# A feed-forward chain in fp32: two 512x512 matrices on both halves of an activation, as seven block products

### What is the reference?

```python
# x: (8, 128, 512); every matrix is 512x512 or is put together to one
x = x + (x @ W0[adapter].T) @ Wd.T + bias0            # Wd with block scales
c = x @ W1.T + bias1 + 0.5 * (x @ lora_A[label]) @ lora_B.T
base = einsum('bsi,oi->bso', c, W_org)
q = einsum('bi,ki->bk', c.mean(axis=1), Wq)
coeffs = softmax(einsum('bk,ek->be', q, lora_keys) / sqrt(128))
h = einsum('bsi,eir->bser', c, lora_down)               # "down": 512 -> 8*64
delta = einsum('be,bser,ero->bso', coeffs, h, lora_up)  # "up":   8*64 -> 512
out = x + base + delta
```

### Which lines change?

D0, D1, G0 and G1 are one product of the stacked matrix [down; W_org] with [c of half 0, c of half 1]. It is done as a product of 2x2 blocks with seven block products (P1 to P7, in the order P1, P2, P6, P5, P3, P7, P4) and fifteen sums: four of weight blocks (S), four of activation blocks (T), seven of products. One block product is four output tiles of two k tiles, three passes each. The bias and the eviction of c now go to plain fp32 buffers, and the blocks and their sums are split to hi and lo from there. The sums of weights, of activations and of products for down's output stand on VectorE. For the output, x1 and P7 are added in SBUF by accumulating DMAs that GpSimd issues, P4 stays in the PSUM banks that U0 goes on adding to, and half 1 takes its sum from SBUF. P1 runs between F1 and L1, the other six behind C1, and U0 and U1 follow. The diff is cut to its core.

```diff
@@ -89,9 +89,12 @@
 
     MISC = 3
     banks_of = {("F", 0): [5, 6, 7, 4], ("C", 0): [5, 6, 7, 5], ("F", 1): [6, 7, 5, 6],
-                ("C", 1): [7, 5, 6, 7], ("D", 0): [5, 6, 7, MISC], ("D", 1): [5, 6, 7, 5]}
-    group_no = {(*g, m): KT * n + m for n, g in enumerate(banks_of) for m in range(KT)}
+                ("C", 1): [7, 5, 6, 7]}
+    C_ORDER = [[0, 1, 2, 3], [2, 0, 3, 1]]
+    group_no = {(kind, h, m): KT * n + (C_ORDER[h].index(m) if kind == "C" else m)
+                for n, (kind, h) in enumerate(banks_of) for m in range(KT)}
...
+    LOWER, UPPER = [0, 1, 2, 4], [5, 6, 7, MISC]
+    PRODUCTS = ["P1", "P2", "P6", "P5", "P3", "P7", "P4"]
+    product_banks = {"P1": LOWER, "P2": LOWER, "P6": UPPER, "P5": LOWER, "P3": UPPER, "P7": LOWER, "P4": UPPER}
...
+    out_tiles = [[(m, UPPER[m], 0, HB) for m in range(KT)],
+                 [(m, LOWER[m], 0, HB) for m in range(KT - 1)]
+                 + [(KT - 1, LOWER[-1], 0, HB // 2), (KT - 1, UPPER[0], HB // 2, HB)]]
...
+        c_raw = [sb(f"c_raw{h}", [P, KT, TOK]) for h in range(HALVES)]
+        h_of = [y_pair, c_pair]
...
+        up0, up1 = (staged[chunk_no["up", 0, c] % STAGES] for c in range(CHUNKS))
+        a21, a22 = (staged[chunk_no["worg", 0, c] % STAGES] for c in range(CHUNKS))
+        a11, a12 = (staged[chunk_no["down", 0, c] % STAGES] for c in range(CHUNKS))
+        s1, s2 = (staged[chunk_no["w0", B - 1, c] % STAGES] for c in range(CHUNKS))
+        s3, s4 = a11, a12
+        raw_weights = {"P1": a11, "P2": a12, "P6": s2, "P5": s1, "P7": s3, "P4": a22, "P3": s4}
+        weights_of = {"P1": half_of(down_pair, 0), "P2": half_of(down_pair, 1), "P6": half_of(worg_pair, 0),
+                      "P5": half_of(worg_pair, 1), "P7": half_of(down_pair, 0),
+                      "P4": (x_parts[:, 0, :, :], x_parts[:, 1, :, :]),
+                      "P3": half_of(w1_pair, 0)}
+        acts_of = {"P1": half_of(c_pair, 0), "P2": half_of(c_pair, 1), "P6": half_of(y_pair, 0),
+                   "P5": half_of(y_pair, 1), "P7": half_of(x1_pair, 0), "P3": half_of(c_pair, 0),
+                   "P4": half_of(x1_pair, 1)}
+        b11, b21, b12, b22 = (half for raw in c_raw for half in (raw[:, 0:CK, :], raw[:, CK:KT, :]))
+        t1, t3, t4 = b11, b12, b21
+        act_tiles = {"P1": [b11[:, k, :] for k in range(CK)], "P2": [b21[:, k, :] for k in range(CK)],
+                     "P3": [b22[:, k, :] for k in range(CK)], "P5": [t1[:, k, :] for k in range(CK)],
+                     "P6": [y_tok[k][:, :] for k in range(CK)], "P7": [t3[:, k, :] for k in range(CK)],
+                     "P4": [t4[:, k, :] for k in range(CK)]}
...
+        p1_sb = in_slots(up0, up1)
+        v_sb, d0_sb, w_sb = p1_sb, in_slots(s1, s2), in_slots(a22, a12)
+        d1_sb, p7_sb = [c_raw[1][:, m, :] for m in range(KT)], in_slots(a21, a11)
+        total = [v_sb, w_sb]
...
+            for h, tile_ready in enumerate((w_ready, d1_ready)):
+                for m in range(KT):
+                    pool.wait_ge(tile_ready, m + 1)
+                    pool.dma_start(by_batch(total[h][m]), half_x1(h, m), accum_op=ALU.add).then_inc(added[h][m], 16)
+            for m in range(KT):
+                pool.wait_ge(p7_copied, m + 1)
+                for h in range(HALVES):
+                    pool.wait_ge(added[h][m], 16)
+                    pool.dma_start(total[h][m], p7_sb[m], accum_op=ALU.add).then_inc(added[h][m], 16)
...
-            def split_c(h, m):
+            def raw_c(h, m):
                 g = group_no["C", h, m]
-                if m == 0:
+                if raw_at[h, m] == 1:
                     act.wait_ge(small_in["bias1"], 16)
                 act.wait_ge(group_done, g + 1)
-                nc.scalar.activation(c_of[h][0][:, m, :], bank[group_bank[g]][:, :], ACT.Identity,
-                                     bias=bias1_sb[:, m:m + 1]).then_inc(c_hi, 1)
+                nc.scalar.activation(c_raw[h][:, m, :], bank[group_bank[g]][:, :], ACT.Identity,
+                                     bias=bias1_sb[:, m:m + 1]).then_inc(c_raw_ready, 1)
+            def round_acts(product, k):
+                if product in t_of:
+                    act.wait_ge(t_summed, summed_at[t_of[product], k])
+                else:
+                    act.wait_ge(c_raw_ready, raw_at[{"P1": (0, k), "P2": (0, CK + k), "P3": (1, CK + k)}[product]])
+                if product in ("P7", "P4"):
+                    act.wait_ge(group_done, GROUPS)
+                if product == "P3":
+                    act.wait_ge(product_done, products_to["P1"] + KT)
+                nc.scalar.activation(acts_of[product][0][:, k, :], act_tiles[product][k], ACT.Copy).then_inc(acts_hi, 1)
+            def round_weights(product):
+                if product in ("P1", "P2", "P4"):
+                    n = {"P1": chunk_no["down", 0, 0], "P2": chunk_no["down", 0, 1], "P4": chunk_no["worg", 0, 1]}[product]
+                    act.wait_ge(stage_in[n % STAGES], 16 * (n // STAGES + 1))
+                else:
+                    act.wait_ge(s_summed, {"P5": 1, "P6": 2, "P7": 3, "P3": 4}[product])
+                if product == "P1":
+                    act.wait_ge(a_done, CHUNKS * B)
+                if product == "P7":
+                    act.wait_ge(product_done, products_to["P1"] + KT)
+                if product == "P3":
+                    act.wait_ge(group_done, GROUPS)
+                nc.scalar.activation(weights_of[product][0], by_k(raw_weights[product][:, :]), ACT.Copy)\
+                    .then_inc(product_hi, 1)
+            def split_up(c):
+                n = chunk_no["up", 0, c]
+                act.wait_ge(stage_in[n % STAGES], 16 * (n // STAGES + 1))
+                act.wait_ge(group_done, group_no["F", 1, KT - 1] + 1)
+                nc.scalar.activation(wd_pair[0][:, c * CK:(c + 1) * CK, :], by_k(staged[n % STAGES][:, :]), ACT.Copy)\
+                    .then_inc(up_hi, 1)
+            def copy_p1(m):
+                act.wait_ge(product_done, products_to["P1"] + m + 1)
+                act.wait_ge(up_lo, CHUNKS)
+                nc.scalar.activation(p1_sb[m], bank[LOWER[m]][:, :], ACT.Copy).then_inc(p1_copied, 1)
+            def copy_p7(m):
+                act.wait_ge(product_done, products_to["P7"] + m + 1)
+                nc.scalar.activation(p7_sb[m], bank[LOWER[m]][:, :], ACT.Copy).then_inc(p7_copied, 1)
 
...
-            split_c(0, 1)
-            split_c(0, 2)
+            raw_c(0, 1)
+            round_acts("P1", 0)
+            round_acts("P1", 1)
+            raw_c(0, 2)
+            round_acts("P2", 0)
             copy_y(7)
             split_y(7)
-            split_c(0, 3)
-            split_weight("worg", 0, 0)
+            raw_c(0, 3)
+            round_weights("P1")
+            round_acts("P2", 1)
+            round_weights("P2")
             split_lora_a(1)
-            split_weight("worg", 0, 1)
+            split_x1(1, 0)
+            round_weights("P6")
+            split_x1(1, 1)
+            round_weights("P5")
+            split_x1(1, 2)
+            split_x1(1, 3)
+            for c in range(CHUNKS):
+                split_up(c)
+            round_weights("P7")
+            split_ax(1)
+            raw_c(1, 2)
+            round_weights("P4")
+            copy_p1(0)
+            copy_p1(1)
+            raw_c(1, 0)
+            copy_p1(2)
+            copy_p1(3)
+            round_acts("P6", 0)
+            round_acts("P5", 0)
+            raw_c(1, 3)
+            raw_c(1, 1)
+            round_acts("P6", 1)
+            round_acts("P5", 1)
+            round_acts("P7", 0)
+            exponentials()
+            round_weights("P3")
+            round_acts("P7", 1)
+            round_acts("P3", 0)
+            round_acts("P3", 1)
+            split_h(0, 0)
+            split_h(0, 1)
+            round_acts("P4", 0)
+            round_acts("P4", 1)
+            split_h(0, 2)
+            split_h(0, 3)
             for m in range(KT):
-                split_x1(1, m)
-            for c in range(CHUNKS):
-                split_weight("down", 0, c)
-            for c in range(CHUNKS):
-                split_weight("up", 0, c)
-            split_ax(1)
-            for m in range(KT):
-                split_c(1, m)
-            exponentials()
-            for h in range(HALVES):
-                for t in range(KT):
-                    split_h(h, t)
+                split_h(1, m)
+                copy_p7(m)
...
+            def sum_of_c(h, m):
                 g = group_no["C", h, m]
-                dve.wait_ge(c_hi, KT * h + m + 1)
-                c_ps = bank[group_bank[g]]
-                nc.vector.scalar_tensor_tensor(c_of[h][1][:, m, :], c_ps[:, :], bias1_sb[:, m:m + 1],
-                                               f32(c_of[h][0][:, m, :]), ALU.add, ALU.subtract).then_inc(c_lo, 1)
+                dve.wait_ge(c_raw_ready, raw_at[h, m])
                 batches = slice(HB * h, HB * (h + 1))
```

(287 more changed lines are left out.)

23 lines of the change are left out of this document (6 added, 17 removed).

### Where does the old version spend its time?

One profiled execution on the slowest core, in us unless ns is written; L12 is line 12 of the kernel. 1 busy time (PEld: TensorE's weight loads), 2 busy tenths in 40 slices (PEclk: granted clock), 3 DMA queues, 4 the chain that ended last, 5 costly groups with the idle time before them and its releaser, 6 DMA issues.

```text
span 157.1 us, 2111 instructions
## 1 busy us (share of the span) xinstructions
PE 151.0 (96%) x788; PEld 126.2 (80%) x788; DVE 77.3 (49%) x137; ACT 56.9 (36%) x108; POOL 8.6 (5%) x24
## 2 busy tenths in 40 slices
PE   5899999999799999999999999999999999999992
PEld 2299998799588887888889788778888888889892
DVE  1001999699896972966940354428343423000321
ACT  2001397795679524533901513035443100000000
POOL 2000001135132000000000000000000000000000
PEclk9999999999999999999999999999999999999999
DMA  3899999999948000000000000000000042200224
GB/s 70 264 358 421 406 403 403 403 397 392 333 154 279 10 4 0 0 0 0 0 0 4 0 0 0 0 0 4 0 0 0 0 131 69 67 4 0 67 67 134
DMA packets 10074, 19.03 MB, mean 121 GB/s; under 512 B 1360, under 2 KB 5456, under 8 KB 10064
## 3 DMA queue, kind: packets, MB, share of 16 engines
q1 hardware_dynamic: 8992, 17.57, 30.9%
q0 software_dynamic: 496, 1.05, 1.9%
q10 hardware_dynamic: 576, 0.27, 0.8%
HBM read 16.79 MB, written 2.10 MB: 120 GB/s over the span
## 4 chain that ended last, share of the span: by engine, by line
PE 73%; DMA 10%; POOLq 6%; issue 5%; SPq 4%; ACT 1%; DVE 0%; ACTq 0%
PE bank L696 22%; PE bank L698 22%; PE bank L697 22%; POOLq L294 6%; DMA staged<-w 6%; DMA lora_a_sb<-lora_a 4%; PE bank L805 2%; SPq L252 2%; PE bank L728 1%; PE bank L819 1%; SPq L257 1%; PE bank L744 1%; PE bank L858 1%; SPq L247 0%; ACT y_tok L345 0%
## 5 line engine op out<-in xcount | busy, mean ns | idle before, releaser
L615 DVE TENSOR_TENSOR x<-bank,x 128x512 f32<-128x512 f32 (+1 forms) x9 | 5.7, 633 | 25.4 <-PE bank L698 25.4
L696 PE MATMUL bank<-y_hi,wd_hi 128*128 128x256 f32 (+1 forms) x48 | 15.6, 325 | 0.0
L697 PE MATMUL bank<-y_lo,wd_hi 128*128 128x256 f32 (+1 forms) x48 | 15.3, 318 | 0.0
L698 PE MATMUL bank<-y_hi,wd_lo 128*128 128x256 f32 (+1 forms) x48 | 15.3, 318 | 0.0
L486 DVE TENSOR_TENSOR y_lo<-bank,y_hi 128x512 fp32r<-128x512 f32 x8 | 5.5, 688 | 17.1 <-ACT y_hi L355 17.1
L728 PEld LDWEIGHTS bank<-x,staged 128*128 128x128 f32 x96 | 10.9, 192 | 2.6 <-issue 2.6
L696 PE MATMUL bank<-x1s_hi,w_hi 128*128 128x512 f32 x32 | 12.6, 393 | 0.0
L697 PE MATMUL bank<-x1s_lo,w_hi 128*128 128x512 f32 x32 | 12.5, 391 | 0.0
L698 PE MATMUL bank<-x1s_hi,w_lo 128*128 128x512 f32 x32 | 12.5, 390 | 0.0
L728 PE MATMUL bank<-x,staged 128*128 128x128 f32 x96 | 11.4, 277 | 0.7 <-DMA staged<-w 0.7
L696 PEld LDWEIGHTS bank<-y_hi,wd_hi 128*128 128x128 f32 x48 | 9.1, 190 | 1.3 <-DVE y_lo L486 0.7
(11 more groups left out here) (116 smaller groups left out, 346.9 us busy)
## 6 DMA issues: line engine op xcount, KB each, us to landing
staged<-w SPq DMA_DIRECT2D x18, 512.0 KB, 8.8
x<-xT SPq DMA_DIRECT2D x7, 256.0 KB, 7.2
out<-x SPq DMA_DIRECT2D x7, 256.0 KB, 2.6
staged<-wd SPq DMA_DIRECT2D x2, 512.0 KB, 9.6
staged<-worg SPq DMA_DIRECT2D x2, 512.0 KB, 9.3
staged<-down SPq DMA_DIRECT2D x2, 512.0 KB, 9.2
staged<-up SPq DMA_DIRECT2D x2, 512.0 KB, 4.6
lora_a_sb<-lora_a POOLq DMA_DIRECT2D x8, 64.0 KB, 5.1
```

The lines of the kernel that those rows point to most:

```text
L615: nc.vector.tensor_tensor(x1_tile, by_batch(bank[at][:, :])[:, b0:b1, :], x1_tile, ALU.add)\
L696: nc.tensor.matmul(acc, s_hi, m_hi, start=first, stop=False)
L697: nc.tensor.matmul(acc, s_hi, m_lo, start=False, stop=False)
L698: return nc.tensor.matmul(acc, s_lo, m_hi, start=False, stop=last)
```

### How long did it take before?

| | us |
|---|---|
| median of 3 runs | 157.65 (157.4 to 157.77) |
| profiled execution, its own time | 158.77 |
| its span on the core | 157.1 |
| TensorE busy | 151.0 (96%) |
| weight loads busy (beside the matmuls) | 126.2 (80%) |
| VectorE busy | 77.3 (49%) |
| ScalarE busy | 56.9 (36%) |
| GpSimd busy | 8.6 (5%) |

### What did the forecast say?

The prediction took TensorE to bound the kernel where the change acts: 157.65 us, less 5.4 for eight triples, plus 1.4 of stalls, so 153.6 us, range 151.9 to 156.6.

### Faster or slower?

Faster: a run takes 3.5% less time than it did.

| | before | after |
|---|---|---|
| median, us | 157.71 (157.4 to 157.78, 4 runs) | 152.12 (151.88 to 152.2, 4 runs) |
| profiled execution, its own time | 158.77 | 152.18 |
| its span | 157.1 | 150.5 |
| TensorE busy, instructions | 151.0, 788 | 145.3, 752 |
| VectorE busy | 77.3 | 102.1 |

The ratio is 0.965 (95% interval 0.963 to 0.966): 5.6 us less.

What follows compares the result with a forecast made beforehand.

Steps and rivals of the forecast that it cites:

- Eight triples (three passes of 512 columns each) at 0.68 us go, 5.4 us, all on the path to the end.: TensorE's down and W_org products: 64 triples of passes become 56, saving 5.4 us, all on the path to the end.
- VectorE's added work mostly hides.: VectorE, 64 to 155 us: some 29 us of added sums and splits mostly hide, as it was idle most of that time.
- 1.4 us of TensorE stalls where P1 takes the place of G0.: Between F1 and L1: split of ax ends at 84.6 us, wanted at 83.4; 1.4 us of stalls there and in block products.
- its own terms, 64 us, 14.5, 4.9 and the split's 0.84: VectorE's list before C1: from 64 us, 14.5 us of work, four weight splits (4.9 us), then the split of ax.
- The accumulating DMAs end before the last sums need them.: Output sums: sixteen 256 KB DMAs from about 115 us, even at 2.6 us one after the other, end before the last sums.
- the bad case: At the end: slow, serial accumulating DMAs hold up the last output sums, about 162 us; slower overall was given 0.13.
- The strongest way to the other side: Last output sums wait for SBUF accumulation at the slower DMA rate, one after another: about 162 us; slower overall given 0.13.

### Why was the prediction right, and where its sum was off?

The main cause of the result is the count of TensorE's passes. The seven block products need 56 triples of passes over 512 columns where down and W_org on both halves needed 64; from the end of F1 (the product ahead of the change's first one) to the last matmul TensorE is busy without a visible gap at full clock in both kernels, 81.34 us before and 75.77 after. With the 24 passes of the first block product (P1) done twice, and all else of the change in place, the kernel took 157.51 us, within 0.3% of the time of before. With 24 passes left out of the kernel before, and nothing of the change in it, it took 152.39 us against 152.12 of the changed one, and the stretch 75.90 us. In both directions the time follows the passes.

Point by point:

- **Eight triples (three passes of 512 columns each) at 0.68 us go, 5.4 us, all on the path to the end.** Right: putting them back lengthened the stretch by 5.40 us. A further 0.13 us that the forecast didn't count came from the halved last tile of G1: 24 passes of 256 columns, 0.12 us apart, cost more than twelve of 512, 0.227 apart. The Trainium skill, page "TensorE: Matmul & The Clock Gate", section "Back-to-back issue gap", has N / 2.4 + 2.5 ns for the isolated warm gap, about 216 ns at 512 columns, and about 131 ns as the sustained figure. This trace shows 227 ns sustained, so for this kernel the first figure is near and the second does not hold.
- **VectorE's added work mostly hides.** Right, and nearly all of it hid: VectorE was busy 52.1 us in that stretch against 29.2, and TensorE lost under 0.1 us to it. Over the whole run the added work was 24.8 us, where the forecast had some 29.
- **1.4 us of TensorE stalls where P1 takes the place of G0.** This is the term that was mis-sized: the stall was 0.08 us. The place was rightly named, VectorE's split of ax (the result of lora_A) that C1's first tile needs, and it holds with nothing to spare: the split ended at 81.76 us and its pass began at 81.86, where the forecast had 84.6 and 83.4. Counted from F1's end (72.67 us before, 71.73 after), the split came after 10.0 us instead of 11.9, and was wanted after 10.1 instead of 10.7. The 1.9 us are three things. Half of them comes from adding up durations: between 62.6 and 81.8 us VectorE has 23 instructions in a row, and 18 of them start 0.08 us before the one ahead is over (1.22 lasts, 1.14 from start to start; 0.68 and 0.60), 1.45 us in all, less 0.4 us of small gaps. Another 0.5 us is that this list began 9.1 us ahead of F1's end and not 8.7. The last 0.4 us lies in the sum itself: its own terms, 64 us, 14.5, 4.9 and the split's 0.84, give 84.2 and not 84.6. And 83.4 was 0.6 us too late, since F1's end, P1's 5.44 us and the 4.66 us from L1's first pass to C1's LoRA pass in the kernel before give 82.8. The Trainium skill, page "Perfetto Trace Analysis", section "Optimizing Scalar/DVE Operations", says that the write-acknowledgement half of a profiled instruction's overhead overlaps with the next instruction. The trace agrees that there is such an overlap, of 0.08 us; it doesn't show what share of the overhead that is. That there was no margin was measured: with one further split of 1.14 us moved ahead of it TensorE lost 1.16 us more there, and the kernel took 153.27 us, 1.15 more.
- **The accumulating DMAs end before the last sums need them.** The outcome came true, but by luck: the forecast's sum doesn't give it. It took them to run from 115 us, at 2.6 us each one after the other, as a plain store takes. Sixteen of these end at 156.6 us, behind the last sums and behind the forecast of 153.6 itself, and at 5.1 us each at 196.6, not near the 162 us that it named as the bad case. Measured, they began at 111.2 us, and the fifteenth landed at 142.1: 2.1 us each, and the sixteenth some 1.6 us later. A single one landed only 9.5 to 10.8 us after its issue, but they overlap. Had they taken 2.6 us each from 111.2 us on, the last would have landed at 152.8, past the last matmul, and the kernel would have been several us slower (an estimate from these numbers). Eight more of them took 16.7 us and lengthened the span by 14.3, so the leg had some 2.4 us to spare. It is the second limit of this kernel, close behind TensorE. With the sixteen sums on VectorE and none of these DMAs the stretch was 75.82 us: as they stand they cost nothing.
- **The strongest way to the other side**, the last sums waiting for the DMAs, did happen in the small: the sums of half 0 waited for DMAs up to 142.1 us, where TensorE's last pass for them had started at 136.4. Nothing came of it, since half 1's products were still being made until 147.5 us.

The result, 152.12 us, lies 1.5 us under the forecast of 153.6: 1.3 for the stall that didn't come and 0.13 for the tile.

What stays open is small: on a chip where the times scattered by 2 us, the variant with the sums on VectorE could not be told from the changed kernel by its times (152.93, 151.89 to 153.97); its stretch from F1's end to the last matmul, 75.82 us, says that they are the same.

### What carries over to other kernels?

Where one engine is busy without a gap, a change is worth the work that it takes off that engine, however much it adds to the others, as long as each added chain arrives in time; so find for every added chain the one instruction that needs it, and compare the two in time. Sum an engine's list by the steps from start to start, not by durations: over some twenty instructions the 0.08 us each came to 1.45 us, where nothing was to spare. Look for a short hold in the steps from start to start too: a list of waits that had none hid one of 0.08 us, and the gap of 0.1 us between split and pass was not slack but the time from the one's end to the other's start. Multiply out a chain of transfers (count times price, from its start) before calling it hidden. And compare two traces from a point behind the start-up, since that part alone moved by up to 3.8 us between executions (F1 ended between 71.59 and 75.41 us), with waits that no edit had put there.

### What did the hardware show beyond that?

- Accumulating DMAs within SBUF stream slowly. In 125 to 130 us they kept the 16 DMA engines fully busy (share 1.26) at 153 GB/s as counted, where the loads in the first third of the same kernel ran at about 400 GB/s. x1, in runs of 512 bytes, cost 2.1 us for 256 KB when eight were added. The DMAs that add the block product P7, in rows of 2 KB, released the sums of half 0, two for each sum, at 132.43, 135.44, 138.21 and 142.11 us: six in 9.7 us, 1.6 us each. That the length of the runs makes the difference is likely and was not tried by itself.
- They disturb VectorE and TensorE by nothing that can be seen: VectorE's 128x512 sums took 0.69 us amid that traffic and 0.68 without it, and TensorE's passes of 512 columns were 0.227 us apart in both. The Trainium skill, page "SBUF — State Buffer", section "Terms", says that DMA uses SBUF ports separate from those of the engines; the trace agrees, by these numbers.
- With x1 added twice, TensorE waited 3.56 us near the end for the first sum, which frees the bank of its last twelve passes, and the passes after it came at the lower clock level (1.2 GHz): the granted clock was 0.59 over 150 to 160 us, and passes of 256 columns were 0.21 us apart instead of 0.12.

```profile
152.53 0.58 PE L984 MATMUL bank<-c_hi,wd_hi 128*128 128x256 f32 x1 [3.56 <-DVE staged L857]
152.91 0.41 PE L985 MATMUL bank<-c_lo,wd_hi 128*128 128x256 f32 x1
153.12 0.41 PE L986 MATMUL bank<-c_hi,wd_lo 128*128 128x256 f32 x1
```
